# A two-layer graph network: record zeros from a record buffer, waits in parts, finer pair comparisons, later roots, and other loads of the last tiles

**Profiler page.** One profiled execution on the slowest core, in us unless ns is written; L12 is line 12 of the kernel. 1 busy time (PEld: TensorE's weight loads), 2 busy tenths in 40 slices (PEclk: granted clock), 3 DMA queues, 4 the chain that ended last, 5 costly groups with the idle time before them and its releaser, 6 DMA issues.

```text
span 942.6 us, 19652 instructions
## 1 busy us (share of the span) xinstructions
PE 827.7 (88%) x5447; PEld 609.9 (65%) x5447; DVE 525.1 (56%) x2126; ACT 474.8 (50%) x1903; POOL 429.1 (46%) x430
## 2 busy tenths in 40 slices
PE   5667179999999979897979877996999999999997
PEld 3236068988988879786868767885444445444444
DVE  6987369999979969686867767966000003000002
ACT  1104269999979968686958766972010102000001
POOL 1687377777777777777777777300000000000000
PEclk9755679999989989898979897998999999999999
DMA  9899966655666656565656556345778886788872
GB/s 246 219 248 281 245 201 180 194 174 178 199 166 175 181 165 181 159 190 153 172 165 191 166 134 185 136 154 241 265 286 306 295 296 251 272 286 310 293 266 69
DMA packets 164780, 199.64 MB, mean 212 GB/s; under 512 B 117870, under 2 KB 134557, under 8 KB 158274
## 3 DMA queue, kind: packets, MB, share of 16 engines
q1 hardware_dynamic: 132728, 138.31, 49.0%
q10 hardware_dynamic: 18634, 45.80, 14.0%
q0 software_dynamic: 13312, 14.48, 5.3%
HBM read 118.83 MB, written 78.68 MB: 210 GB/s over the span
## 4 chain that ended last, share of the span: by engine, by line
PE 37%; POOL 28%; issue 15%; DMA 12%; SPq 4%; DVE 2%; ACTq 1%; ACT 1%; POOLq 0%; DVEq 0%
PE acc L931 29%; POOL records L491 28%; DMA records<-stage 5%; DMA records<-zeros 3%; DMA stage<-metaX 3%; PE acc L859 2%; PE acc L820 2%; SPq L348 2%; PE acc L864 2%; SPq L326 1%; PE acc L802 1%; PE acc L854 1%; DVE z_sb L1317 1%; SPq L352 1%; DMA rec<-records 1%
## 5 line engine op out<-in xcount | busy, mean ns | idle before, releaser
L491 POOL DMA_INDIRECT records<-stage x416 | 426.5, 1025 | 168.9 <-issue 121.3
L859 PE MATMUL acc<-ohw,ohd 128*128 128x128 f32 (+1 forms) x1300 | 277.8, 297 | 0.0
L931 PE MATMUL acc<-arena,ohd 128*128 128x512 f32 (+1 forms) x700 | 270.9, 550 | 7.7 <-ACT ohd L693 7.7
L635 ACT ACTIVATE arena<-acc 128x256 f32<-128x256 f32 (+1 forms) x625 | 239.4, 383 | 51.8 <-PE acc L864 39.2
L1176 DVE TENSOR_SCALAR ohd<-iotaD,rec 128x128 f32<-128x128 f32 x650 | 200.1, 308 | 110.5 <-DMA rec<-records 61.9
L864 PE MATMUL acc<-rec,ohs 128*128 128x66 f32 x1300 | 229.1, 259 | 0.0
L931 PEld LDWEIGHTS acc<-arena,ohd 128*128 128x128 f32 x700 | 126.1, 191 | 152.5 <-issue 152.3
L589 ACT ACTIVATE ohw<-ohs,rec 128x128 f32<-128x128 f32 x450 | 182.6, 406 | 57.2 <-DVE ohs L1177 57.2
L859 PEld LDWEIGHTS acc<-ohw,ohd 128*128 128x128 f32 x1300 | 209.1, 201 | 0.0
L864 PEld LDWEIGHTS acc<-rec,ohs 128*128 128x128 f32 x1300 | 207.4, 201 | 0.3
L854 PE MATMUL acc<-ohs,ohd 128*128 128x128 bf16 (+1 forms) x650 | 148.2, 228 | 67.3 <-ACT edge_buf L637 40.8
(11 more groups left out here) (176 smaller groups left out, 496.9 us busy)
## 6 DMA issues: line engine op xcount, KB each, us to landing
arena<-wmat SPq DMA_DIRECT2D x50, 1562.5 KB, 7.0
wmat<-arena ACTq DMA_DIRECT2D x72, 390.5 KB
rec<-records SPq DMA_DIRECT2D x25, 884.0 KB, 5.3
records<-zeros SPq DMA_DIRECT2D x19, 884.0 KB
stage<-in_edge_attr_dram SPq DMA_DIRECT2D x103, 128.0 KB
wmat<-arena ACTq DMA_DIRECT2D x24, 391.0 KB
records<-stage POOLq DMA_INDIRECT x416
records<-zeros ACTq DMA_DIRECT2D x6, 884.0 KB, 13.8
```

What stands on the lines that cost most here:

```text
L491: pool.indirect_dma_start(out=records[:, :], out_offset=bass.IndirectOffsetOnAxis(ap=stage[0:n, k, c, REC:ROW].bitcast(I32), axis=0), in_= ...
L635: act.activation(rows[:, par, :, at:at + n], work[j % 2][:, 0:2 * P].rearrange("p (m n) -> p m n", m=2)[:, :, 0:n], ACT.Copy)
L859: pe.matmul(b[:, P:P + n], ohd[:, s, :], ohw[:, s, P - n:P], start=True, stop=(j < TC - 1), skip_group_check=True)
L931: mm = pe.matmul(acc[:, lo:hi], hslot[:, k, :], wslot[:, k, lo:hi], start=first, stop=False, skip_group_check=True)
```

**Old kernel.**

| what | value |
|---|---|
| time, median of 3 runs | 943.15 us (943.05 to 944.64) |
| the profiled execution's own time | 944.47 us |
| its span | 942.6 us |
| TensorE busy | 827.7 us, 88% |
| GpSimd scatters (L491) | 416, mean 1025 ns, idle before them 168.9 us in total, mostly 0.30 us each |
| record rows of the first four units in place | 24.8 us |
| zero tiles 14 and 15, the fifth pair from SyncE's queue, issued | 66.49 to 71.34 us |
| pair comparisons on VectorE | 4 operations of 128x2500, 11.16 us, from 62.76 us |
| last record load issued | 600.0 us |
| TensorE busy from 564 to 627 us | 55.1 us |
| one row tile of a product (seven banks) | about 5.6 us |
| last of the seven residual sums (L1298) | ends at 650.50 us |

**Computes.**

```python
h = relu(layernorm(x))
y = h @ W_lin + b_lin                                   # [3125, 128]
msg = y[dst] + edge_attr @ W_edge + b_edge              # edge_index = (src, dst)
x = x + relu(segment_sum(msg, src))

h = relu(layernorm(x))
# edges (src, dst, weight) and one loop of weight 1 for each node
deg = segment_sum(w, row); dinv = rsqrt(deg) where deg > 0
norm = dinv[row] * w * dinv[col]
h = relu(segment_sum(norm * (h @ W1)[col], row) + b1)
h = segment_sum(norm * (h @ W2)[col], row) + b2
x = x + h
```

**Modification.** Four things, the declarations of tiles and semaphores left out.

- The zeros of the record tensor come from the last record buffer, set to zero on GpSimd, in pieces of 7072 bytes instead of 1768. Three semaphores count tiles 0 to 5, 6 to 14 and 15 to 24. GpSimd waits for the second group after unit 2 and for the third ahead of unit 8. The load into the last record buffer waits for all.
- The one-hot comparison of dst tiles is cut into 17 operations of 25 chunks in place of 4 of 100.
- Tile 22's record load takes the path of the tiles before it, tile 23's remains in the tail, and tile 24's is cut into four pieces with a semaphore each, issued when the buffer is free.
- On ScalarE the root of the first group stands ahead of row 0 and each later root behind the first row of the group before it. On VectorE the coefficients of groups 2 to 6 come after the loop over the groups.

```diff
@@ -252,14 +255,14 @@
         FIRST = 3
         EARLY = (FIRST + 1) * UNIT
         PARTS = ((0, EARLY), (EARLY, C))
-        ZFIRST = 6
+        ZFIRST, ZMID, MIDDLE = 6, 15, 8
         G = 5
-        PAIRS = [(c, min(C, c + 20 * G)) for c in range(0, C - 20, 20 * G)]
-        PAIRS[-1] = (PAIRS[-1][0], C)
+        PAIRS = [(c, min(C, c + 5 * G)) for c in range(0, C, 5 * G)]
         PIECE = 5
         WEIGHED = range(2, TC, 3)
         BY_ACT = TC - len(WEIGHED)
         STORES = 4
+        LOADS = ((0, 5), (5, 12), (12, 19), (19, TC))
         EDGE_ADDS = (4, 8, 12, 16, 20)
         FROM = 3
         ADD = 1
@@ -322,9 +325,14 @@
 
         def zero_tile(eng, t, done):
 
-            at = records[t * P * TC:(t + 1) * P * TC, :].rearrange("(p j) r -> p (j r)", p=P)
-            eng.dma_start(at.rearrange("p (a r) -> p a r", a=4),
-                          zeros[:, 0:TC * REC // 4].unsqueeze(1).broadcast_to([P, 4, TC * REC // 4])).then_inc(done, 16)
+            eng.dma_start(records[t * P * TC:(t + 1) * P * TC, :].rearrange("(p j) r -> p j r", p=P),
+                          rec[:, NREC - 1, :, :]).then_inc(done, 16)
+
+        def all_zeroed(eng):
+
+            eng.wait_ge(zeros_first, 16 * ZFIRST)
+            eng.wait_ge(zeros_mid, 16 * (ZMID - ZFIRST))
+            eng.wait_ge(zeros_rest, 16 * (T - ZMID))
 
         @block.sync
         def _(sp):
@@ -362,7 +370,7 @@
                     stage_edges(n + 1, k)
                     stage_meta(n + 1, k)
                     for t in range(zeroed, min(T, zeroed + 2)):
-                        zero_tile(sp, t, zeros_rest)
+                        zero_tile(sp, t, zeros_mid if t < ZMID else zeros_rest)
                     zeroed = min(T, zeroed + 2)
 
             sp.wait_ge(pos_ready, 2)
@@ -393,6 +401,8 @@
                     return sp.value_load(unitI[0:1, bass.ds(t, 1)], min_val=0, max_val=UNITS - 2)
 
                 def load_records(t, m):
+                    if m == NREC - 1:
+                        all_zeroed(sp)
                     sp.wait_ge(rec_free, t + 1)
                     at = records[bass.ds(t * (P * TC), P * TC), :].rearrange("(p j) r -> p j r", p=P)
                     sp.dma_start(rec[:, m, :, :], at).then_inc(rec_in[m], 16)
@@ -412,20 +422,23 @@
                 with sp.Fori(0, (T - 3) // NREC) as q:
                     for m in range(NREC):
                         tile_records(q * NREC + m, m)
-                for t in range((T - 3) // NREC * NREC, T - 3):
+                for t in range((T - 3) // NREC * NREC, T - 2):
                     tile_records(t, t % NREC)
-                next_units(unit(T - 3), UNITS - 2)
-
-                ends = [sp.value_load(tailI[0:1, q:q + 1], min_val=1, max_val=2 * NSTG) for q in range(2)]
+                next_units(unit(T - 2), UNITS - 2)
+
+                end = sp.value_load(tailI[0:1, 0:1], min_val=1, max_val=2 * NSTG)
                 for n in range(2 * NSTG):
                     k = n % NSTG
                     sp.wait_ge(scattered[k], (UNITS - 1 + n // NSTG) * 16 * STG)
                     if n < NSTG:
                         stage_load(UNITS - 1, k, last=(k == NSTG - 1))
-                    for q, end in enumerate(ends):
-                        with sp.If(end == n + 1):
-                            load_records(T - 3 + q, (T - 3 + q) % NREC)
-                load_records(T - 1, (T - 1) % NREC)
+                    with sp.If(end == n + 1):
+                        load_records(T - 2, (T - 2) % NREC)
+                last = records[(T - 1) * P * TC:T * P * TC, :].rearrange("(p j) r -> p j r", p=P)
+                sp.wait_ge(rec_free, T)
+                for n, (lo, hi) in enumerate(LOADS):
+                    sp.dma_start(rec[:, (T - 1) % NREC, lo:hi, :], last[:, lo:hi, :]).then_inc(
+                        last_in[n - 1] if n else rec_in[(T - 1) % NREC], 16)
 
 
                 sp.wait_ge(row_ready, T)
...
@@ -481,6 +493,7 @@
                       allow_small_or_imprecise_dtypes=True).then_inc(pool_consts, 1)
             pool.iota(pcol[:, :], [[0, 1]], base=0, channel_multiplier=1,
                       allow_small_or_imprecise_dtypes=True).then_inc(pool_consts, 1)
+            pool.memset(rec[:, NREC - 1, :, :], 0.0).then_inc(rec_zero, 1)
             pool.memset(zeros[:, :], 0.0).then_inc(zeros_set, 1)
             pool.memset(x_sb[:, 0, :], 0.0).then_inc(pads_set, 1)
             pool.memset(we[:, :], 0.0).then_inc(pads_set, 1)
@@ -503,13 +516,19 @@
 
             fast = sorted_fits(pool)
             with pool.If(fast):
-                pool.wait_ge(zeros_rest, 16 * (T - ZFIRST))
-                with pool.Fori(FIRST, UNITS - 1) as n:
-                    for k in range(NSTG):
-                        pool.wait_ge(stage_in[k], n * 32 + 16)
-                        pool.sem_inc(pool_turn, 1)
-                        for c in range(STG):
-                            scatter(k, c)
+                def scatter_units(lo, hi):
+
+                    with pool.Fori(lo, hi) as n:
+                        for k in range(NSTG):
+                            pool.wait_ge(stage_in[k], n * 32 + 16)
+                            pool.sem_inc(pool_turn, 1)
+                            for c in range(STG):
+                                scatter(k, c)
+
+                pool.wait_ge(zeros_mid, 16 * (ZMID - ZFIRST))
+                scatter_units(FIRST, MIDDLE)
+                pool.wait_ge(zeros_rest, 16 * (T - ZMID))
+                scatter_units(MIDDLE, UNITS - 1)
                 for k in range(NSTG):
                     pool.wait_ge(stage_in[k], UNITS * 32 - 16 + (16 if k == NSTG - 1 else 0))
                     for c in range(STG):
@@ -534,7 +553,7 @@
         def _(act):
             act.wait_ge(ident_set, 1)
             act.activation(spread[:, :, :], ident[0:T, 0:T].unsqueeze(2).broadcast_to([T, T, P]), ACT.Copy).then_inc(spread_set, 1)
-            act.wait_ge(zeros_set, 1)
+            act.wait_ge(rec_zero, 1)
             for t in range(ZFIRST):
                 zero_tile(act, t, zeros_first)
             act.dma_start(x_sb[:, 1:T, :], x[NR:N, :].rearrange("(t p) f -> p t f", p=P)).then_inc(x_in, 16)
@@ -678,15 +697,28 @@
                 copy_sums(1, sumT, P)
                 act.wait_ge(deg_safe, 1)
                 act.activation(degpos[:, :], deg[:, :], ACT.Sqrt).then_inc(deg_sqrt, 1)
-            for g in range(NB):
-                at = slice(group(g)[0], group(g)[-1] + 1)
+
+            def root(g, n=4):
+
+                at = bass.ds(g * 4, n)
                 act.wait_ge(ln_var, g + 2)
                 act.activation(std[:, at], std[:, at], ACT.Sqrt).then_inc(ln_std, 1)
+
+            root(0)
+            with act.If(1 - fast):
+                with act.Fori(1, NB - 1) as g:
+                    root(g)
+                root(NB - 1, 1)
             for r in range(2):
                 with act.If(fast):
                     def scale_rows(q, c):
 
                         k, t = slot_of(r, c), q * 4 + c
+                        if r == 0 and c % 4 == 1:
+                            if isinstance(q, int):
+                                root(NB - 1, 1)
+                            else:
+                                root(q + 1)
                         act.wait_ge(w_used, t + (1 + r * T))
                         if r == 0:
                             act.wait_ge(coef_ready, q + (c // 4 + 1))
@@ -1075,6 +1107,9 @@
             link(dve.tensor_reduce(far[:, :], dhiB[:, 0:FIRST * UNIT], mybir.AxisListType.X, ALU.max))
             link(dve.scalar_tensor_tensor(out=bad[:, 0:1], in0=far[:, :], scalar=float(ZFIRST), in1=bad[:, 0:1],
                                           op0=ALU.is_ge, op1=ALU.add))
+            link(dve.tensor_reduce(far[:, :], dhiB[:, 0:MIDDLE * UNIT], mybir.AxisListType.X, ALU.max))
+            link(dve.scalar_tensor_tensor(out=bad[:, 0:1], in0=far[:, :], scalar=float(ZMID), in1=bad[:, 0:1],
+                                          op0=ALU.is_ge, op1=ALU.add))
             dve.wait_ge(next_in, 16)
             link(dve.tensor_scalar(listF[0:PL - 1, 0, 0:1], listI[0:PL - 1, 1, LROW:LROW + 1], float(OFF), None, ALU.add))
             link(dve.tensor_tensor(bad[0:PL - 1, 3:4], listF[0:PL - 1, 1, LROW - 1:LROW], listF[0:PL - 1, 0, 0:1], ALU.is_gt))
...
@@ -1170,7 +1205,11 @@
                 def one_hots(q, u):
                     m, j, s = (u // TC) % NREC, u % TC, u % 4
                     r = rec[:, m, j, :]
-                    if j == 0:
+                    if isinstance(q, int) and q * NREC + u // TC == T - 1:
+                        for n, (lo, _) in enumerate(LOADS[1:]):
+                            if j == lo:
+                                dve.wait_ge(last_in[n], 16)
+                    elif j == 0:
                         dve.wait_ge(rec_in[m], q * 16 + (16 + 16 * (u // (NREC * TC))))
                     dve.wait_ge(built, q * (NREC * TC) + (u + 1))
```

(18 more changed lines are left out.)

**After the run.** New time over old: 0.9734, so faster.

| | before | after |
|---|---|---|
| time, median | 943.59 us (943.05 to 944.64, 4 runs) | 919.07 us (917.35 to 921.35, 4 runs) |
| span of the profiled execution | 942.6 us | 915.3 us |

The ratio is 0.9734, with a 95% interval of 0.9716 to 0.9752: 24.5 us by the medians.

What follows compares the result with a forecast made beforehand. GpSimd's scatters were taken to bound the kernel up to about 598 us, TensorE after that. Gains of 14 us (scatters), 4 us (last tiles) and 9 us (first product) sum to 27 us, giving 916 us, range 906 to 926.

Steps and rivals of the forecast that it cites:

- the 13 us stall ahead of the 49th scatter: GpSimd's 12.98 us wait behind the last zeros: claimed to go, as the middle wait's nine tiles are issued by about 70 us.
- What comes back of the stall as waits on stage loads: GpSimd's scatters: stage loads still queue behind the zeros left, so 3 us come back as waits, leaving 10 us gained.
- Shorter comparisons of dst tiles on VectorE: Scatters beside the long pair comparisons were slow, 7 us in all; pieces a quarter the size give back about 2 us.
- An earlier first scatter, from faster zeros: Kernel start: 7 KB pieces speed the zeroing the first scatter waits for; 2 us taken of the 3.9 us there.
- The earlier load of the third tile from the end: End of the scatters: its last buffer is done four scatters earlier, 5 us, of which 4 are counted.
- An earlier start of the first product, from later roots: First product: row 0 ready near 646, only bank 6 waits until about 650; tile ends near 651 instead of 660, 9 us.
- The other side: Early scatters wait as long for stage loads and landings, and ScalarE alternating roots with row scaling delays TensorE: 948 us.

**Why the prediction came close, and which of its steps missed.**

The time was forecast at 916 us and measured at 919.07. That it came so close was luck, because two errors nearly cancelled: by the two traces the scatters gave 22.9 us where 14 were forecast, and the last tiles and the first product together 4.4 us where 13 were.

**The main cause.** The zeros leave in pieces of 7072 bytes instead of 1768, the full DMA engines move 348 GB/s instead of 275, and the loads that feed GpSimd's scatters spend less time behind zeros. With the old pieces (and their old source, the small zero tile) put back alone, waits in three parts kept, the kernel took 0.9906 of the time before instead of 0.9734, which is 16 of the 25 us; with the new pieces and one wait for all zeros it took 0.9771, 3.5 us more than the changed kernel. The prices of the parts overlap and do not add up to the 25 us. The prediction gave the 13 us stall ahead of the 49th scatter to the separate wait, and to the pieces only 2 us at the first scatter. That step failed. Without the faster pieces the separate wait turns most of the stall into another: GpSimd then waited 20.0 us in total on stage loads, against 5.4 us in the changed kernel, and of a lead of 12.2 us at the 49th scatter 8.2 were left at the 401st, against 23.0.

**What comes back of the stall as waits on stage loads: 3 of 13 us forecast.** Between the 33rd scatter, behind VectorE's comparisons of dst tiles, and the 401st the lead over the kernel before grew from 7.3 to 23.0 us, 15.7 us where 10 were forecast. Two stage waits of 2.4 and 2.2 us ahead of the stall went as well, and one of 1.7 us came. Large pieces left less to come back than forecast.

**Shorter comparisons of dst tiles on VectorE: 2 us forecast.** The mechanism was right, the size was not. A scatter takes 2.4 to 3.4 us beside a comparison of 2.8 us and 1.1 to 1.4 us beside one of 0.71 us. The lead grows by 5.7 us across them, and long comparisons put back alone made the kernel 0.88% slower, 8.3 us. The prediction knew of 7 us and kept 2 without a reason from a row.

**An earlier first scatter, from faster zeros: 2 us forecast, 2.2 measured.** The size is right where it is measured, but it was not free to add to the rest. GpSimd also has to read the flag that chooses the path, which VectorE writes at about 90 us, before the 49th scatter. Two altered kernels that move no work before 500 us started the first one at 25.4 and 25.6 us in place of 26.8, stood 3 us ahead at the 17th, then paused 3.8 and 3.9 us for the flag and came to the 49th at 92.4 and 92.5 us, the changed kernel at 92.1. The prediction did not have this wait, which ends last once the zeros are out of the way.

**The earlier load of the third tile from the end: 4 us forecast, 1.7 measured.** The load does come four scatters earlier: the tile's first one-hot stands 27.6 us earlier than before, 4.7 us more than the scatters. But the next tile's load is still released by its own last scatters, and VectorE had to wait for it until 563.24 us; at the last weight row the lead was 24.6 us. The prediction looked at the last tile's load and passed over the one between.

**An earlier start of the first product, from later roots: 9 us forecast, 2.6 measured.** The prediction read that TensorE waited for ScalarE's first row, and took the whole time from the last projection for that wait. In fact TensorE stood in a branch over code that is not run, 5.68 us from 645.0 in the kernel before, and only then waited for row 0, for 3.46 us until 654.4. Only the second part could be won, and 0.8 us of it went to the branch, which takes 6.49 us in the changed kernel. It ends there at 626.9 us, after the last residual sum at 625.4, so the branch sets the start and no longer the roots. With the old order put back alone the product started 27.8 us behind the last weight row instead of 25.1; with three of the four weight reads held back until the branch was over, the branch took 3.74 us and the distance was 22.5 us. The times of these two kernels scatter too much to show effects of this size; the traces show them.

**The other side.** Alternating roots with row scaling did not hold TensorE up: from the start of the first product to the end of the kernel both traces have 288.1 us.

**What to carry to other kernels.**

Where the DMA engines are full, look first at the size of the pieces of what fills them: a separate wait for the part that is needed helps only if what is queued behind the rest is not needed either. When a wait is removed, list what else the same engine has to pass before it goes on (a branch, the next buffer's load) and subtract only down to the latest of them; a long idle time that ends in one named wait may be two in a row. And where a load is made earlier, price the load after it too.

**What the runs showed of the hardware that was not expected.**

A branch of TensorE to code far ahead cost 3.74 us with idle DMA engines and 5.68 to 6.83 us with 1562 KB reads in flight, in the rows of eight traces, one with idle engines and seven with reads; the table of waits puts such time down as "issue".

The first scatter took 1.15 us when it began before VectorE's run of 25 comparisons of 352 columns (25.62 us, with the run at 26.03) and 3.55 us when it began inside it (26.80 us, with the run at 25.87). That puts kernels with the same work up to there about 3 us apart: with the three weight reads held, a change that acts only after 600 us, the 17th scatter stood at 46.76 us, against 49.80 in the trace of the changed kernel. It does not last: at the 49th, behind the flag, they stood at 92.51 and 92.09 us.

It was not tried whether large pieces from the small zero tile, or only their number for each transfer, make the difference in rate; the old source and the old pieces were put back together.
